# Finer waits in the first three steps, and unordered last scatters, in a graph network layer

## The diff under test

In the first slots TensorE waits for the high half of x, and for the low half only ahead of the passes that read it; the waits for w2 and w3 stand ahead of the layers that read them. ScalarE makes the high half of step 1 ahead of the second ReLU pass of step 0. The bias loads move from ScalarE's queue into SyncE's, between the other loads. Three last groups (22, 23, 24) instead of two are counted against the groups before them, so that group 22's scatters wait for nothing of group 21; this needs a third row of receivers and 10 counts instead of 6. The last scatters run over 112 partitions instead of 106, with indices out of bounds in the last six. A scatter waits for ScalarE's rows only ahead of these rows. SyncE instead of GpSimd waits for all scatters to land.

```diff
@@ -93,7 +93,9 @@
     assert edge_tail == edge_lanes * TAIL_SUB and 0 < edge_lanes <= LANES
     CHUNKS = GROUPS * SUB + TAIL_SUB
     STEPS = FIRST_EDGE + GROUPS + 1
-    CLOSE = GROUPS - 1
+    CLOSE, NEAR = GROUPS - 2, 3
+    COUNTS = (NEAR - 1) * SUB + TAIL_SUB
+    scatter_lanes = -(-edge_lanes // 16) * 16
 
     ZERO_SUB, CLEAR_RUNS = 2, 5
     CLEAR = LANES * ZERO_SUB * CLEAR_RUNS
...
@@ -137,7 +139,7 @@
 
 
 
-    loops = [(2 * RING, min(CLEARS, ADD0 - 2)),
+    loops = [(3 * RING, min(CLEARS, ADD0 - 2)),
              (ADD0 + RING, ADD_END - RING), (ADD_END + RING, PLAIN - RING),
              (FIRST_EDGE + 6, FIRST_EDGE + GROUPS - 3)]
...
@@ -367,8 +370,16 @@
             load_weight("w1x", w1[0:D, :])
             sp.dma_start(xin[:, 0, 1, :, :].rearrange("p j d -> p (j d)"), first[:, 1]
                          ).then_inc(x_loaded[0], 16)
+            with nc.allow_non_contiguous_dma(reason="a bias of 256 words, once"):
+                sp.dma_start(bias1[:, :], b1.rearrange("(k p) -> p k", p=LANES)).then_inc(
+                    bias1_loaded, 16)
             load_weight("w2", w2)
             load_tile(Step(0, 2))
+            with nc.allow_non_contiguous_dma(reason="a bias of 256 words, once"):
+                sp.dma_start(bias2[:, :], b2.rearrange("(k p) -> p k", p=LANES)).then_inc(
+                    bias2_loaded, 16)
+            sp.dma_start(bias3[:, :], b3.unsqueeze(0).to_broadcast([LANES, D])).then_inc(
+                bias3_loaded, 16)
             load_weight("w3", w3)
             sp.dma_start(dst_i[:, 0:GROUPS * SUB].rearrange("p (g j) -> p g j", j=SUB),
                          dst[0:GROUPS * STEP].rearrange("(g p j) -> p g j", p=LANES, j=SUB)
...
@@ -377,11 +388,10 @@
                          dst[GROUPS * STEP:n_edges].rearrange("(p j) -> p j", j=TAIL_SUB)
                          ).then_inc(dst_loaded, 16)
             load_weight("w1a", w1[D:2 * D, :])
-            for n in range(2):
-                load_dst_row(dst_add[:, (CLOSE - 1 + n) % 2, :], written_loaded[n], CLOSE - 1 + n,
-                             STEP)
-
-            sp.wait_ge(constants, 5)
+            for n in range(NEAR):
+                load_dst_row(dst_near[:, n, :], near_loaded[n], CLOSE - 1 + n, STEP)
+
+            sp.wait_ge(constants, 6)
 
             def slot(s):
                 if s.c < CLEARS:
...
@@ -407,8 +417,6 @@
                     last = gc == GROUPS
 
                     reached(sp, sums_done, ahead.count(plus=-2))
-                    if gc < 2:
-                        sp.wait_ge(n_written_done, SUB + TAIL_SUB)
                     load_dst_row(dst_add[:, gc % 2, :], dst_add_loaded[gc % 2], group,
                                  edge_tail if last else STEP)
                     load_edges(gc, group, edge_lanes if last else LANES, TAIL_SUB if last else SUB)
...
@@ -460,6 +468,9 @@
             run_slots(sp, slot)
             for n in range(2):
                 sp.wait_ge(stored[n], all_stored(n))
+            for n in range(RING):
+                uses = [c for c in range(FIRST_EDGE, STEPS) if c % RING == n]
+                sp.wait_ge(scattered[n], 16 * sum(subs(c) for c in uses))
 
 
         @block.gpsimd
...
@@ -473,6 +484,8 @@
             nc.gpsimd.memset(eps[:, :], EPS).then_inc(constants, 1)
             nc.gpsimd.iota(spare_i[:, :].rearrange("p (a b) -> p a b", b=2),
                            pattern=[[0, SUB // 2], [LANES, 2]], base=nodes, channel_multiplier=1
+                           ).then_inc(constants, 1)
+            nc.gpsimd.iota(out_i[:, :], pattern=[[0, CHUNKS]], base=2 * nodes, channel_multiplier=0
                            ).then_inc(constants, 1)
             nc.gpsimd.memset(upto[:, 0, :], 1.0).then_inc(masks_cleared, 1)
             nc.gpsimd.memset(upto[:, 1, :], 0.0).then_inc(masks_cleared, 1)
...
@@ -554,14 +567,18 @@
                         rows_of = out_at[:, f.slot(2)]
                     else:
                         rows_of = out_i[:, f.c * SUB:f.c * SUB + J]
-                    if J > act_norms(step):
-                        reached(pool, y_done, step.count(plus=1))
-                    reached(pool, y_part_done, step.count(plus=1))
                     if 1 <= f.c < CLOSE:
                         reached(pool, scattered[(step - 1).slot(RING)],
                                 (f - 1).turns(RING, 16 * SUB, 16 * SUB))
+                    if J > act_norms(step):
+                        reached(pool, y_done, step.count(plus=1))
                     apart()
+                    if f.c == GROUPS:
+                        P = scatter_lanes
                     for j in range(J):
+                        if j == J - act_norms(step):
+                            reached(pool, y_part_done, step.count(plus=1))
+                            apart()
                         nc.gpsimd.indirect_dma_start(
                             out=out[:, :], in_=y[0:P, step.c // 2 % 2, step.c % 2, j, :],
                             in_offset=None, out_offset=bass.IndirectOffsetOnAxis(
...
@@ -570,9 +587,6 @@
                         ).then_inc(scattered[step.slot(RING)], 16)
 
             run_slots(pool, slot)
-            for n in range(RING):
-                uses = [c for c in range(FIRST_EDGE, STEPS) if c % RING == n]
-                pool.wait_ge(scattered[n], 16 * sum(subs(c) for c in uses))
 
 
         @block.scalar
...
@@ -591,22 +605,16 @@
                     reached(act, z_done, step.count(KD, m + 1))
                     nc.scalar.activation(hi[:, step.slot(2), m, 0:N], z[:, m, 0:N], ACT.Relu,
                                          bias=bias[:, m:m + 1]).then_inc(high_done, 1)
+                    if z is z1 and step.c == 0 and m == 0:
+                        high_of_x(Step(0, 1))
                     nc.scalar.activation(z[:, m, 0:N], z[:, m, 0:N], ACT.Relu,
                                          bias=bias[:, m:m + 1]).then_inc(relu_done, 1)
-                    if z is z1 and step.c == 0 and m == 0:
-                        high_of_x(Step(0, 1))
-
-            with nc.allow_non_contiguous_dma(reason="two biases of 256 words, once"):
-                for to, b in ((bias1, b1), (bias2, b2)):
-                    act.dma_start(to[:, :], b.rearrange("(k p) -> p k", p=LANES)).then_inc(
-                        layer_biases_loaded, 16)
-            act.dma_start(bias3[:, :], b3.unsqueeze(0).to_broadcast([LANES, D])).then_inc(
-                bias3_loaded, 16)
+
             act.wait_ge(x_transposed, 1)
             nc.scalar.copy(x_hi[:, 0, :], xT[:, 0, :]).then_inc(first_x_high, 1)
             nc.scalar.copy(x_hi[:, 1, :], xT[:, 1, :]).then_inc(x_high, 1)
-            act.wait_ge(layer_biases_loaded, 32)
-            act.wait_ge(constants, 5)
+            act.wait_ge(bias1_loaded, 16)
+            act.wait_ge(constants, 6)
 
             def slot(s):
                 if exists(s):
...
@@ -628,6 +636,8 @@
                     nc.scalar.activation(std[0:P, step.slot(2), 0:J],
                                          mean_var[0:P, step.slot(2), 0:J, 1], ACT.Sqrt,
                                          bias=eps[0:P, :]).then_inc(std_done, 1)
+                if s.c == 1:
+                    act.wait_ge(bias2_loaded, 16)
                 if exists(s - 1):
                     relu_of(s - 1, z2, bias2, h2_hi, z2_done, h2_relu, h2_high, h2_split)
                 if now := pair_of(s):
...
@@ -713,15 +723,14 @@
 
             def count_written(n):
 
-                group, j = (CLOSE, n) if n < SUB else (GROUPS, n - SUB)
-                P = LANES if n < SUB else edge_lanes
-                which = slice((CLOSE - 1) % 2, (CLOSE - 1) % 2 + 1) if n < SUB else slice(0, 2)
-                for m in range(2 if group == GROUPS else 1):
-                    dve.wait_ge(written_loaded[m], 16)
+                of = n // SUB
+                group, j, P = CLOSE + of, n % SUB, edge_lanes if of == NEAR - 1 else LANES
+                dve.wait_ge(near_loaded[of], 16)
+                reached(dve, n_written_done, n - 1)
                 nc.vector.tensor_scalar(
-                    written[0:P, n, 0:which.stop - which.start, :], dst_add[0:P, which, :],
+                    written[0:P, n % 2, 0:of + 1, :], dst_near[0:P, 0:of + 1, :],
                     dst_f[0:P, group * SUB + j:group * SUB + j + 1], None, ALU.is_equal, ALU.add,
-                    accum_out=n_written[0:P, group - CLOSE, j:j + 1]).then_inc(n_written_done, 1)
+                    accum_out=n_written[0:P, of, j:j + 1]).then_inc(n_written_done, 1)
 
             def mark_out_count(group, P, J):
                 if group.c < GROUPS:
...
@@ -743,7 +752,7 @@
                 reached(dve, out_spare_done, group.count(plus=1))
                 n = n_above
                 if group.c >= CLOSE:
-                    dve.wait_ge(n_written_done, SUB + TAIL_SUB)
+                    dve.wait_ge(n_written_done, COUNTS)
                     nc.vector.tensor_tensor(n_both[0:P, 0:J], n_above[0:P, 0:J],
```

(27 more changed lines are left out.)

## What the kernel has to compute

```python
aggr = segment_sum(edge_attr, dst, num_segments=50000)
h = relu(concat([x, aggr], -1) @ W1 + b1)
h = relu(h @ W2 + b2)
x = layernorm(x + h @ W3 + b3)
```

## The kernel as it stood

| | |
|---|---|
| median of three runs | 1305.19 us (1305.01 to 1305.27) |
| profiled execution, its own time | 1307.22 us |
| its span in the profile | 1305.4 us |
| PE (TensorE matmul) busy | 1277.5 us, 98% of the span |
| DVE (VectorE) busy | 1164.3 us, 89% |
| ACT (ScalarE) busy | 977.1 us, 75% |
| POOL (GpSimd) busy | 517.4 us, 40% |
| chain that ended last | PE 96%, DVE 1%, issue 1%, ACT 1% |

### Its profile

How to read it: one execution, slowest core, us unless ns; L and a number is a source line. 1 busy time by engine, 2 the same in 40 slices (tenths; PEclk the granted TensorE clock), 3 DMA queues, 4 the chain that set the end, 5 groups by cost and what they waited for, 6 DMA issues and landing times.

```text
span 1305.4 us, 25934 instructions
## 1 busy us (share of the span) xinstructions
PE 1277.5 (98%) x7690; PEld 1125.8 (86%) x7690; DVE 1164.3 (89%) x2557; ACT 977.1 (75%) x1700; POOL 517.4 (40%) x525
## 2 busy tenths in 40 slices
PE   8999999999999999999999999999999999999993
PEld 7888888888888888888888888888898888888882
DVE  5998888888888999999999999999988888888884
ACT  5787878787878788888888788878866656565652
POOL 0000000000000555656555556565422767666764
PEclk9999999999999999999999999999999999999996
DMA  8666776677654678677687786775634434444421
GB/s 291 213 240 249 261 265 240 242 265 257 247 209 156 187 208 252 203 217 238 196 249 205 213 246 204 225 229 158 190 113 143 123 124 141 129 139 130 148 78 55
DMA packets 94421, 257.12 MB, mean 197 GB/s; under 512 B 17190, under 2 KB 31136, under 8 KB 81996
## 3 DMA queue, kind: packets, MB, share of 16 engines
q1 hardware_dynamic: 62864, 207.56, 45.3%
q0 software_dynamic: 30816, 48.78, 16.6%
q10 hardware_dynamic: 688, 0.13, 0.1%
HBM read 116.85 MB, written 142.03 MB: 198 GB/s over the span
## 4 chain that ended last, share of the span: by engine, by line
PE 96%; DVE 1%; issue 1%; ACT 1%; DMA 0%; POOL 0%; ACTq 0%; SPq 0%; POOLq 0%; DVEq 0%
PE z L962 57%; PE z L1017 27%; PE xT L925 10%; PE xT L1031 3%; DMA raw_w1x<-in_L_gnn_W_dram 0%; POOL out_dram L565 0%; DVE y L881 0%; ACT h_hi L592 0%; DVE stats L886 0%; ACT z L594 0%; DVE h_lo L683 0%; DVE a_lo L675 0%; DVE x_lo L794 0%; DVE mean_var L895 0%; ACT x_hi L583 0%
## 5 line engine op out<-in xcount | busy, mean ns | idle before, releaser
L592 ACT ACTIVATE h_hi<-z,bias 128x512 fp32r<-128x512 f32 (+1 forms) x492 | 338.5, 688 | 198.8 <-PE z L962 191.9
L594 ACT ACTIVATE z<-z,bias 128x512 f32<-128x512 f32 (+1 forms) x492 | 323.7, 658 | 0.0
L683 DVE TENSOR_TENSOR h_lo<-z,h_hi 128x1024 fp32r<-128x1024 f32 (+1 forms) x246 | 296.9, 1207 | 1.2 <-ACT z L594 1.2
L523 POOL DMA_INDIRECT aggr_table<-sums,add_at x98 | 172.6, 1761 | 120.5 <-DMA aggr_table<-sums,add_at 79.0
L675 DVE TENSOR_TENSOR x_lo<-xT,x_hi 128x1024 fp32r<-128x1024 f32 (+2 forms) x121 | 147.1, 1216 | 69.1 <-ACT x_hi L583 67.5
L1017 PE MATMUL z<-hi_w,h_hi 128*128 128x256 f32 (+1 forms) x980 | 198.9, 284 | 2.0 <-DVE y L881 2.0
L1017 PE MATMUL z<-hi_w,h_lo 128*128 128x256 f32 (+1 forms) x980 | 196.9, 282 | 0.0
L1017 PE MATMUL z<-lo_w,h_hi 128*128 128x256 f32 (+1 forms) x980 | 196.8, 282 | 0.0
L653 ACT ACTIVATE y<-y,minus_mean,rstd 128x256 f32<-128x256 f32 (+1 forms) x344 | 182.9, 595 | 2.1 <-DVE minus_mean L830 2.1
L886 DVE BATCH_NORM_STATS2 stats<-y 128x6 f32<-128x256 f32 (+1 forms) x490 | 172.2, 414 | 6.1
L1017 PEld LDWEIGHTS z<-hi_w,h_hi 128*128 128x128 f32 (+1 forms) x980 | 159.2, 189 | 12.2 <-issue 2.2
(11 more groups left out here) (92 smaller groups left out, 2062.9 us busy)
## 6 DMA issues: line engine op xcount, KB each, us to landing
aggr_table<-zeros SPq DMA_DIRECT2D x40, 1280.0 KB, 9.5
out_dram<-y SPq DMA_DIRECT2D x48, 1024.0 KB, 4.0
xin<-in_x_dram SPq DMA_DIRECT2D x47, 1024.0 KB
dst_add<-in_dst_dram SPq DMA_DIRECT2D x50, 256.0 KB, 4.3
e_in<-in_edge_attr_dram SPq DMA_DIRECT2D x24, 512.0 KB, 5.2
x_edge<-xg SPq DMA_DIRECT2D x24, 512.0 KB, 5.9
xin<-x_edge SPq DMA_DIRECT2D x24, 512.0 KB, 4.9
xg<-in_x_dram,x_from POOLq DMA_INDIRECT x98
```

What stands on the lines that cost most here:

```text
L523: nc.gpsimd.indirect_dma_start(out=table[:, :], in_=sums[0:P, pair.slot(2), j, :], in_offset=None, out_offset=bass.IndirectOffsetOnAxis(ap ...
L592: nc.scalar.activation(hi[:, step.slot(2), m, 0:N], z[:, m, 0:N], ACT.Relu, bias=bias[:, m:m + 1]).then_inc(high_done, 1)
L594: nc.scalar.activation(z[:, m, 0:N], z[:, m, 0:N], ACT.Relu, bias=bias[:, m:m + 1]).then_inc(relu_done, 1)
L683: nc.vector.tensor_tensor(lo[:, step.slot(2), :, 0:N], kept[:, :, 0:N], hi[:, step.slot(2), :, 0:N].bitcast(FP32), ALU.subtract).then_inc( ...
```

## On the chip

The edit saved 1.0% of the run time.

The changed kernel took 1292.39 us (median of five runs, 1292.05 to 1292.83) against 1305.19 us before: 12.8 us less, a ratio of 0.9899 with a 95% interval of 0.9888 to 0.9910. The executions of the kernel before lie in two clusters, near 1305.1 and 1306.5 us, at mean granted clocks of 0.990 to 0.993; the profiled one (1307.22 us) lies 0.5 us above the upper. So the two profiles differ by 15.2 us of span, 2.4 us more than the medians do, and a term read from the profile of before alone has to be checked against the runs.

The account below looks back on a forecast made before the run. The prediction took TensorE as the bound, busy for 1277.5 of 1305.4 us, with gains only at the two ends: 1305.2 - 5.0 (start) - 7.3 (end) = 1292.9 us, stated as 1293.2, range 1290.6 to 1296.4 us.

Parts of the forecast that it names:

- The last scatters over 112 partitions: End: if 112 partitions behave as 128 do, 0.6 us less issue and 4.3 us less landing.
- Group 22 waits for nothing: End: group 22's scatter starts at about 1281.15 instead of 1283.51 us, no longer waiting for the one before: 2.4 us.
- SyncE waits for the scatters: End of the program: who waits for the last scatters to land changes little; no time counted.
- The waits of the first slots: Start: about 1.4 us from TensorE's wait for x's low half, 2.0 us from its wait for w3's low half.
- The clock: Start, after the w3 stall: granted clock was 0.60 for 4.30 us; without the stall about 1.6 us come back.
- the prediction's slower case: Bias loads delay w2's split some 3 us, VectorE lags, clock drops, 112 partitions land slowly: about 1308 us; chance of slower 0.02.
- VectorE's added counts: VectorE: four added counts and the wider ones may cost a little slack, taken as 0.

## Review

### Why the prediction was nearly right in sum, and wrong in two terms

The prediction was 1293.2 us; measured were 1292.39. The main cause of the measured 12.8 us is the end of the program: with the end alone undone (106 partitions, GpSimd waiting for the last landing, group 22 waiting for group 21's scatters, and every scatter for all of its rows) the kernel took 1300.99 us, so the end gives 8.6 of them and the start 4.2 to 4.5.

- **The last scatters over 112 partitions.** Expected: 0.6 us of issue and 4.3 us of landing, if 112 behave as 128 do. With 106 put back alone the kernel took 1297.44 us, 5.05 more. This is the largest single term. Over 106 partitions the last scatter landed in 6.6 us, and the last two left in 480 packets, with the DMA engines mostly busy to zero to two tenths; over 112 it landed in 2.5 us, and the two left in 96 packets. Other numbers of partitions were not run.
- **Group 22 waits for nothing.** Expected: 2.4 us, from a wait of 2.37 us for group 21's scatters to land. The traces show 2.2. With the end alone undone, that wait is back at 2.39 us; in the changed kernel GpSimd still stands 1.30 us, until group 22's first rows are normalized (1273.88 us) and 0.86 us more (1274.74 us). The other 1.1 us come from group 21, whose first scatter no longer waits for ScalarE's rows and began that much earlier, beyond the 0.86 us of the start. The prediction counted from the first rows without naming this second wait; the two were not undone apart.
- **SyncE waits for the scatters.** The prediction said that who waits for the last scatters to land changes little. This step failed: with GpSimd waiting again instead of SyncE, and nothing else changed, the kernel took 1294.06 us, 1.67 more, with the landing unchanged at 2.5 us. The sign was in the profile of before: its last scatter landed at 1295.82 + 6.7 = 1302.5 us, and the span went on for 2.9 us, which the prediction did not ask about. What GpSimd does in these 1.5 us was not taken apart.
- **The waits of the first slots.** Expected: 1.4 us at step 1, where TensorE waited for the low half of x, and 2.0 us for the wait for w3 ahead of step 2's first layer. From the second block of step 0 to the next transposes the kernel before needed 5.95 us and the changed one 4.59, so 1.36; with the wait for w3 put back alone the kernel took 1294.66 us, so 2.27 more.
- **The clock.** The prediction charged 1.6 us to every execution, from the one profile of before, in which the granted clock was 0.60 for 4.30 us after the wait for w3. This step was mis-sized: the profiled execution took 1307.22 us against a median of 1305.19. With the same stall of 2.03 us put back alone, the granted clock stayed at 1.00 in the profile, and the median rose by 2.27 us, so by little more than the stall. With the whole start undone, and so the earlier stall of 1.43 us too, three of five runs were 1.25 us above the other two, and the profile of an upper one showed the slow matmuls again (4.61 us for 12, against 3.08 with the one stall alone). Counted from these two clusters the start is worth 4.3 us in the faster runs and 5.6 in the slower. By this the term was not there to be won back in the executions that set the median of before; that their clock stays up is inferred from the times.
- **The loads.** Not in the sum: with the biases out of ScalarE's queue, w1x could be split about 0.7 us earlier; with them put back there alone the kernel took 1292.78 us, so the time moved by 0.4 us at most. The delay of w2 by some 3 us behind the bias loads, on which the prediction's slower case rested and for which it named no row, did not come: its split began at 9.02 us instead of 10.30.
- **VectorE's added counts** were taken as 0, and the traces bear that out: in the 100 us that follow the start, VectorE was busy for 98.17 and TensorE for 100.00.

So 1.6 us too many for the clock and 1.7 too few for who waits at the end cancelled by luck; the sum was nearer than its terms.

### What to carry to other kernels

Read the last transfer of a program by itself: its landing, and the time from there to the end of the span, were paid in full here. Where a program ends with GpSimd scatters over a number of partitions like 106, try padding them with out-of-bounds indices, as to 112 here (5.05 us), and try another engine than GpSimd for the last wait (1.67 us here). Before a cost is read from one profile, compare that execution's time with the median: where it lies above, as by 2 us here, some of its costs may not be there in most runs.

### What the runs showed of the hardware

- At the end of the program an indirect scatter over 106 partitions, a row of 1 KB from each, took 1.58 us to issue and 6.6 us to land; one over 112, six of them with an index out of bounds, took 0.96 and 2.5. The Trainium skill, DMA: Bandwidth & Descriptors, section "Anatomy of one DMA — SWDGE (gpsimd) path", puts the fixed part of one DMA from GpSimd at about 2.0 us. The 2.5 us over 112 partitions and the median of 2.4 us over 128 lie near that; the 6.6 us over 106 do not, nor does the longest of the changed kernel's scatters over 128 from 1224 us on, 6.2 us, which had loads of 0.8 MB beside it.
- When GpSimd is the engine that waits at the end, the span ends 2.9 us after the last scatter has landed (5.37 - 2.5), and 1.4 us (3.87 - 2.5) when SyncE waits.
- TensorE's granted clock stayed at its upper level, 2.4 GHz, behind one stall of 2.03 us. Behind stalls of 1.43 and 2.03 us, 9 us apart, it fell to a mean of 0.71 between 24 and 28 us in the profiled run. Why one and not the other was not settled.
